# An attention block: the last two products of each score tile placed between those of the next tile

## The diff under test

In the S stage, P5 and P3 of tile t no longer stand behind all four tiles: P5 of tile t stands after P7 of tile t + 1, and P3 of tile t after P6 of tile t + 1. VectorE and ScalarE take their instructions in an order to match; the row maxima of the two halves are now taken in turn, with a semaphore for each half. The operations and their number stay the same.

```diff
@@ -49,11 +49,19 @@
     S_PROD = 28
 
     s_at = {}
-    for t in range(HT):
-        for j, name in enumerate(("P1", "P7", "P2", "P6", "P4")):
-            s_at[name, t] = 5 * t + j
-        s_at["P5", t] = 5 * HT + t
-        s_at["P3", t] = 6 * HT + t
+    S_ORDER = []
+    for t in range(HT + 1):
+        if t < HT:
+            S_ORDER += [("P1", t), ("P7", t)]
+        if t > 0:
+            S_ORDER += [("P5", t - 1)]
+        if t < HT:
+            S_ORDER += [("P2", t), ("P6", t)]
+        if t > 0:
+            S_ORDER += [("P3", t - 1)]
+        if t < HT:
+            S_ORDER += [("P4", t)]
+    s_at = {p: i for i, p in enumerate(S_ORDER)}
 
     x_d = x.rearrange("b (t p) h w -> b p t (h w)", p=P)
     w_parts = qkv_w.rearrange("(s t p) c -> s p t c", s=3, p=P)
@@ -178,7 +186,8 @@
         q3_kept, t_seed, base_copied, tf_done = sem("q3_kept"), sem("t_seed"), sem("base_copied"), sem("tf_done")
         tsum_done, th_done, tl_done = sem("tsum_done"), sem("th_done"), sem("tl_done")
         gp_step, g_step, g_ready = sem("gp_step"), sem("g_step"), sem("g_ready")
-        row_step, ebias_ready, exp_done = sem("row_step"), sem("ebias_ready"), sem("exp_done")
+        row_step = [sem(f"row_step{j}") for j in range(NH)]
+        ebias_ready, exp_done = sem("ebias_ready"), sem("exp_done")
         inv_step, psc_ready = sem("inv_step"), sem("psc_ready")
         ph_done, pl_done = sem("ph_done"), sem("pl_done")
         split_seen, store_seen, stats_seen = sem("split_seen"), sem("store_seen"), sem("stats_seen")
@@ -447,28 +456,33 @@
                 more = not last
                 if more:
                     load_x(b)
-                for t in range(3):
+                s_copy(b, 0)
+                s_p7(b, 0)
+                s_c11(b, 0)
+                s_v(b, 0)
+                for t in (1, 2):
                     s_copy(b, t)
                     s_p7(b, t)
                     s_c11(b, t)
                     s_v(b, t)
+                    s_c12(b, t - 1)
                 if more:
                     x_norm(bn, 0)
-                    x_high(bn, 0)
                 s_copy(b, 3)
                 s_p7(b, 3)
                 if more:
+                    x_high(bn, 0)
+                s_c11(b, 3)
+                if more:
                     x_norm(bn, 1)
-                s_c11(b, 3)
+                s_v(b, 3)
+                s_c12(b, 2)
                 if more:
                     x_high(bn, 1)
-                s_v(b, 3)
-                if more:
                     for c in (2, 3):
                         x_norm(bn, c)
                         x_high(bn, c)
-                for t in range(HT):
-                    s_c12(b, t)
+                s_c12(b, 3)
                 exps(b, 0)
                 exps(b, 1)
                 u_high(b, 0)
@@ -695,17 +709,17 @@
                 first, second = (c21_done, c22_done) if t >= HT else (c11_done, c12_done)
                 wait(dve, first, HT, b, t % HT + 1)
                 wait(dve, second, HT, b, t % HT + 1)
-                v.tensor_reduce(rm[:, t:t + 1], sp[:, t, :], axis=AX.X, op=ALU.max).then_inc(row_step, 1)
+                v.tensor_reduce(rm[:, t:t + 1], sp[:, t, :], axis=AX.X, op=ALU.max).then_inc(row_step[i // HT], 1)
 
             def row_bias(b, j):
 
-                r, c = slice(HT * HALVES[j], HT * HALVES[j] + HT), ROWS * j
+                r = slice(HT * HALVES[j], HT * HALVES[j] + HT)
                 wait(dve, g_ready, 1, b, 1)
-                wait(dve, row_step, NH * ROWS, b, c + HT)
-                v.tensor_tensor(hm[:, r], rm[:, r], gcol[:, r], ALU.add).then_inc(row_step, 1)
-                wait(dve, row_step, NH * ROWS, b, c + HT + 1)
-                v.tensor_tensor(nm[:, r], gcol[:, r], hm[:, r], ALU.subtract).then_inc(row_step, 1)
-                wait(dve, row_step, NH * ROWS, b, c + HT + 2)
+                wait(dve, row_step[j], ROWS, b, HT)
+                v.tensor_tensor(hm[:, r], rm[:, r], gcol[:, r], ALU.add).then_inc(row_step[j], 1)
+                wait(dve, row_step[j], ROWS, b, HT + 1)
+                v.tensor_tensor(nm[:, r], gcol[:, r], hm[:, r], ALU.subtract).then_inc(row_step[j], 1)
+                wait(dve, row_step[j], ROWS, b, HT + 2)
                 v.tensor_scalar(eb[:, r], nm[:, r], esc[:, 0:1], None, ALU.mult).then_inc(ebias_ready, 1)
 
             def inverse(b, j):
@@ -852,30 +866,32 @@
                 if more:
                     norm_b(bn)
                     norm_c(bn)
+                s_c22(b, 0)
                 s_c21(b, 1)
+                row_max(b, 0)
+                row_max(b, 4)
+                s_c22(b, 1)
                 s_c21(b, 2)
+                row_max(b, 1)
+                row_max(b, 5)
+                s_c22(b, 2)
+                s_c21(b, 3)
+                row_max(b, 2)
                 if more:
                     x_low(bn, 0)
-                s_c21(b, 3)
-                if more:
-                    x_low(bn, 1)
-                s_c22(b, 0)
-                row_max(b, 0)
-                s_c22(b, 1)
-                row_max(b, 1)
-                s_c22(b, 2)
-                row_max(b, 2)
                 s_c22(b, 3)
                 row_max(b, 3)
                 row_bias(b, 0)
-                if more:
+                row_max(b, 6)
+                if more:
+                    x_low(bn, 1)
                     x_low(bn, 2)
+                row_max(b, 7)
+                row_bias(b, 1)
+                if more:
                     x_low(bn, 3)
                     key_bias(bn)
                     e_sum(bn, 0)
-                for i in range(HT, MT):
-                    row_max(b, i)
-                row_bias(b, 1)
                 if more:
                     e_sum(bn, 1)
                     e_sum(bn, 2)
@@ -960,32 +976,35 @@
             def s_stage(b, last):
                 bn = nxt(b)
                 wait(pe, tl_done, 7, b, 7)
-                for t in range(HT):
-                    if t == 0:
-                        wait(pe, o_evac, NH * CT, b, 6 - NH * CT)
-                    else:
-                        wait(pe, c11_done, HT, b, t)
-                    s_product(b, t, S_A, D21, "R11", True)
-                    if t < 2:
-                        wait(pe, o_evac, NH * CT, b, 4 + t - NH * CT)
-                    else:
-                        wait(pe, c21_done, HT, b, t - 1)
-                    if t == 1 and not last:
-                        group_means(bn)
-                    s_product(b, t, S_D[t % 2], M3, "E3", True)
-                    wait(pe, p1_copied, HT, b, t + 1)
-                    s_product(b, t, S_A, D11, "R21", False)
-                    s_product(b, t, S_B[t], M2, "E2", False)
-                    if t == 1 and not last:
-                        group_vars(bn)
-                    wait(pe, p7_kept, HT, b, t + 1)
-                    s_product(b, t, S_D[t % 2], D12, "E4", False)
-                for t in range(HT):
-                    wait(pe, v_kept, HT, b, t + 1)
-                    s_product(b, t, S_B[t], M1, "E1", False)
-                for t in range(HT):
-                    wait(pe, c22_done, HT, b, t + 1)
-                    s_product(b, t, S_B[t], M4, "R22", False)
+                for t in range(HT + 1):
+                    if t < HT:
+                        if t == 0:
+                            wait(pe, o_evac, NH * CT, b, 6 - NH * CT)
+                        else:
+                            wait(pe, c11_done, HT, b, t)
+                        s_product(b, t, S_A, D21, "R11", True)
+                        if t < 2:
+                            wait(pe, o_evac, NH * CT, b, 4 + t - NH * CT)
+                        else:
+                            wait(pe, c21_done, HT, b, t - 1)
+                        if t == 1 and not last:
+                            group_means(bn)
+                        s_product(b, t, S_D[t % 2], M3, "E3", True)
+                    if t > 0:
+                        wait(pe, v_kept, HT, b, t)
+                        s_product(b, t - 1, S_B[t - 1], M1, "E1", False)
+                    if t < HT:
+                        wait(pe, p1_copied, HT, b, t + 1)
+                        s_product(b, t, S_A, D11, "R21", False)
+                        s_product(b, t, S_B[t], M2, "E2", False)
+                        if t == 1 and not last:
+                            group_vars(bn)
+                    if t > 0:
+                        wait(pe, c22_done, HT, b, t)
+                        s_product(b, t - 1, S_B[t - 1], M4, "R22", False)
+                    if t < HT:
+                        wait(pe, p7_kept, HT, b, t + 1)
+                        s_product(b, t, S_D[t % 2], D12, "E4", False)
 
             def u_stage(b):
                 if b[0] is None and b[1] == 0:
```

More of the change, by code:

```diff
@@ L460, in one @@
                 if more:
-                    x_norm(bn, 1)
+                    x_high(bn, 0)
                 s_c11(b, 3)
                 if more:
+                    x_norm(bn, 1)
```

(5 more changed lines are left out.)

## What the kernel has to compute

```python
hn = group_norm(x) * gamma + beta            # x: 16 x 512 x 32 x 32, 32 groups
q, k, v = split(einsum('bchw,oc->bohw', hn, qkv_w) + qkv_b)      # each 512 x 1024 per image
attn = softmax(einsum('bnc,bmc->bnm', q, k) / sqrt(512))         # 1024 x 1024 per image
out = einsum('bnm,bmc->bnc', attn, v)
return x + einsum('bchw,oc->bohw', out, proj_w) + proj_b
```

## Where the time went without the edit

| what | before |
|---|---|
| median of 3 runs | 2135.56 us (2135.49 to 2140.22) |
| the profiled execution: time, span | 2139.32 us, 2137.6 us |
| TensorE matmul busy | 1961.7 us, 92% |
| VectorE busy | 1348.3 us, 63% |
| ScalarE busy | 1077.8 us, 50% |
| mean granted TensorE clock | 0.974 |
| chain that ended last, by engine | PE 62%, DVE 23%, issue 7%, DMA 4%, ACT 3% |
| TensorE waits of L949 put down to DVE `ul` L664 | 65.7 us, 45 times |
| TensorE waits of L949 put down to DVE L673 | 31.0 us, 16 times |

### One profiled run, no edit

The page is one execution under the profiler, slowest core; times in us unless marked ns, Lnnn a source line. Parts: engine busy times, 40 slices in busy tenths (PEclk is TensorE's granted clock), DMA queues, the critical chain, the costliest instruction groups (busy, mean ns, idle before and its releaser), DMA issues.

```text
span 2137.6 us, 25233 instructions
## 1 busy us (share of the span) xinstructions
PE 1961.7 (92%) x8810; PEld 874.0 (41%) x8810; DVE 1348.3 (63%) x2178; ACT 1077.8 (50%) x1469; POOL 3.8 (0%) x12
## 2 busy tenths in 40 slices
PE   6488989989898998989989898998989999898998
PEld 3133434434343443434434343443434434343443
DVE  7757485764757557485764757567385764758542
ACT  2447364563626547363563726556263563726443
POOL 0000000000000000000000000000000000000000
PEclk9799999999999999999999999999999999999999
DMA  4014325052341414325052331414325052332314
GB/s 148 0 40 79 118 40 146 13 114 85 65 133 32 111 56 89 109 40 158 1 109 89 72 126 29 119 51 94 105 40 158 9 114 77 70 128 40 94 45 119
DMA packets 316856, 174.42 MB, mean 82 GB/s; under 512 B 273440, under 2 KB 273440, under 8 KB 316704
## 3 DMA queue, kind: packets, MB, share of 16 engines
q1 hardware_dynamic: 306416, 140.54, 27.0%
q10 hardware_dynamic: 10288, 31.99, 4.4%
HBM read 71.84 MB, written 33.55 MB: 49 GB/s over the span
## 4 chain that ended last, share of the span: by engine, by line
PE 62%; DVE 23%; issue 7%; DMA 4%; ACT 3%; DVEq 0%; SPq 0%; ACTq 0%
PE bank L949 10%; PE bank L1057 10%; PE bank L1059 10%; PE bank L1058 10%; PE bank L950 10%; PE bank L951 10%; DVE rm L698 4%; DMA pt<-pq 3%; DVE gacc L622 3%; DVE xl L593 3%; DVE sp L658 2%; DVE pq L722 2%; ACT sp L391 2%; DVE ul L664 1%; DVE el L613 1%
## 5 line engine op out<-in xcount | busy, mean ns | idle before, releaser
L1057 PE MATMUL bank<-pt,uh 128*128 128x512 f16 x1024 | 388.8, 380 | 2.8 <-DMA pt<-pq 2.8
L1058 PE MATMUL bank<-pt,uh 128*128 128x512 f16 x1024 | 388.7, 380 | 0.0
L1059 PE MATMUL bank<-pt,ul 128*128 128x512 f16 x1024 | 388.7, 380 | 0.0
L722 DVE SCALAR_TENSOR_TENSOR pq<-sp,psc,pq 128x1024 f16<-128x1024 f32 x128 | 163.9, 1281 | 154.7 <-ACT pq L399 154.6
L729 DVE SCALAR_TENSOR_TENSOR ob<-bank,cu,ob 128x512 f32<-128x512 f32 x128 | 95.7, 748 | 247.3 <-PE bank L1059 247.3
L399 ACT ACTIVATE pq<-sp,psc 128x1024 f16<-128x1024 f32 x128 | 146.3, 1144 | 131.0 <-DVE psc L717 76.7
L1006 PE MATMUL bank<-bh,xh 128*128 128x512 f16 x512 | 194.2, 379 | 18.3 <-DVE ul L664 18.3
L404 ACT ACTIVATE ob<-ob,obias 128x512 f32<-128x512 f32 x128 | 86.9, 714 | 228.3 <-DMA ob<-in_x 228.3
L949 PE MATMUL bank<-eh,lh 128*128 128x512 f16 x512 | 195.6, 382 | 0.0
L950 PE MATMUL bank<-el,lh 128*128 128x512 f16 x512 | 195.3, 381 | 0.0
L951 PE MATMUL bank<-eh,ll 128*128 128x512 f16 x512 | 195.2, 381 | 0.0
(11 more groups left out here) (150 smaller groups left out, 2977.3 us busy)
## 6 DMA issues: line engine op xcount, KB each, us to landing
ob<-in_x SPq DMA_DIRECT2D x128, 256.0 KB, 3.4
out<-ob SPq DMA_DIRECT2D x128, 256.0 KB, 3.1
xs<-in_x ACTq DMA_DIRECT2D x15, 2048.0 KB, 8.6
sp<-in_L_conv_qkv_w SPq DMA_DIRECT2D x8, 256.0 KB, 7.5
xs<-in_x SPq DMA_DIRECT2D x4, 512.0 KB, 12.1
pt<-pq SPq DMA_TRANSPOSE x128, 4.3
sp<-in_L_conv_proj_w SPq DMA_DIRECT2D x1, 1024.0 KB, 10.9
sp<-in_L_conv_qkv_w SPq DMA_DIRECT2D x1, 1024.0 KB, 14.4
```

The lines of the kernel that those rows point to most:

```text
L722: v.scalar_tensor_tensor(out=pq[i % 2][:, N:2 * N], in0=sp[:, t, :], scalar=psc[:, t:t + 1], in1=pq[i % 2][:, 0:N], op0=ALU.mult, op1=ALU. ...
L1057: mm(dst, uh[:, mt, w], pt[:, mt, m], start=(mt == 0), stop=False)
L1058: mm(dst, uh[:, mt, w], pt[:, MT + mt, m], start=False, stop=False)
L1059: ins = mm(dst, ul[:, mt, w], pt[:, mt, m], start=False, stop=(mt == MT - 1))
```

## A guess before measuring

The prediction took VectorE's arrival at the first reciprocal and TensorE's end of the scores as the bound. Two new TensorE waits (3.5 and 2.5 us) make about 6 us, times 15 batches 90 us: 2225 us, range 2195 to 2250.

## On the chip

New time over old: 1.0539, so slower.

| | before | after |
|---|---|---|
| median | 2137.89 us (2135.49 to 2143.41, 4 runs) | 2254.52 us (2240.88 to 2263.45, 4 runs) |
| ratio, 95% interval | | 1.0539 (1.049 to 1.0589) |
| the profiled execution: time, span | 2139.32, 2137.6 us | 2258.83, 2257.1 us |
| TensorE busy | 1961.7 us | 2010.2 us |
| VectorE busy | 1348.3 us | 1348.5 us |

A forecast was written before the change was run, and what follows sets the result against it.

The forecast's parts named there:

- The first wait of TensorE: P3 of tile 0, behind the variance matmul, needs an addition issued after the variance chain: TensorE stands about 3.5 us.
- the scores end about 6 us later: End of the scores on TensorE: two new waits, about 3.5 and 2.5 us, delay it about 6 us.
- The second wait: P3 of tile 3 needs an addition behind P4's addition, a maximum and a split: some 2.5 us more.
- The prediction's other sum: VectorE, last addition to first reciprocal: fourteen operations, 17 us, and small bias steps bring it about 6 us later.
- The way to the other side: Both waits hidden, four maxima leave VectorE's chain between the sums: 15 times 4.9 us saved, 2062 us; chance of faster 0.06.

The follow-up runs named there:

- the first wait gone: Kernel after, with VectorE's addition of P5 of tile 0 moved before the chain that reads the variance matmul: 2173.79 us, ratio to before 1.0177.
- the wait at the end of the scores cut: Kernel after, with VectorE's addition of P5 of tile 3 put right behind the addition for P4: 2268.84 us, ratio to before 1.0603.

## Review

### Why the prediction was wrong

The main cause of the 116.6 us: P3 of tile 0 (the last of the seven block products, P1 to P7, of the first of four score tiles) needs an addition that VectorE has in its order behind the chain of small operations on the variances of the next image. So TensorE stands 3.3 us in the middle of the scores of 15 of the 16 images, and comes back at half the clock. With that one addition moved ahead of the chain the kernel took 2173.8 us instead of 2254.5: 80.7 us, 69% of the loss.

- Slower was forecast, and the place was right: the whole loss, 8.0 us in an image, lies between the start of the scores and the first reciprocal, and from there to the end of the image nothing changed (72.6 us before and after).
- The first wait of TensorE, that of P3 of tile 0, was sized rightly: 3.5 us forecast, 3.3 measured.
- The step that failed is the sum "the scores end about 6 us later": it added a first wait of 3.5 us and a second of 2.5, and put at nothing what a wait does to TensorE. The granted clock was 1.00 before the first wait and 0.50 behind it, and matmuls that start 0.216 us apart at 2.4 GHz started 0.427 apart (four steps from 1085.07 to 1086.78 us). That costs 1.9 us in an image, in the mean. With 14 extra matmuls put into the wait, and the wait for the addition kept, the slow stretch behind it was gone, and the kernel took 2231.2 us, 23.4 less. The forecast of 2225 us, with 2250 as its upper end, lies 29.5 us under the measured time; the missing term is most of that.
- The Trainium skill ("TensorE: Matmul & The Clock Gate", Wait — 56ns, not 53.3ns?) gives 215.7 and 426.7 ns between the starts of such matmuls at the two levels; this trace agrees, with 0.216 and 0.427 us.
- The second wait, that of P3 of tile 3 at the end of the scores, priced at 2.5 us, cost nothing on top. It was there, 2.35 us, but it is off the path: with it cut to 0.8 us the kernel took 2268.8 us, not less, and TensorE's waits for VectorE in the U stage, right behind the scores, rose from 4.6 to 43.2 us. VectorE sets the time there: from its addition for P4 of tile 3, near the end of the scores, to the first reciprocal of the softmax it has no gap above 0.3 us.
- In its place stood a term that the prediction did not write down: P4 of tile 3 now stands behind six more products (7.8 us), while VectorE's part behind it became only 5.6 us shorter. That net 2 us in an image is most of what is left with the first wait gone, 34.5 us over the kernel before: there the first reciprocal comes 2.0 us later than before in the mean. With P4 of tile 3 put two products earlier as well, the kernel took 2156.2 us, 18.2 over the kernel before of its own run (2137.95 us).
- Added up for one image: 3.3 us of wait, 1.9 us of lower clock behind it, 0.5 us at the start of the scores, 7.8 us of products, less 5.6 us of VectorE's work: 7.9 us, against 8.0 measured. That the forecast's 6 us came as near as it did is luck: the 2.5 us of the second wait, which cost nothing, stood where the net 2 us of the order belonged.
- The prediction's other sum, that VectorE's fourteen operations of 17 us bring it to the first reciprocal about 6 us later, counts them from VectorE's last addition and gives no time for that one, so the 6 us can't be worked out from it. Measured were 8.0.
- The way to the other side, both waits hidden and 2062 us, is refuted: with the first removed and the second cut to 0.8 us the kernel took 2189.8 us. VectorE's work taken forward (5.6 us) doesn't pay for the six products (7.8 us).

What stays open: with the second wait cut as well as the first removed, the kernel took 16.0 us more than with the first removed alone. In the two profiled executions, 17.2 us apart, some 9 lie in front of the first reciprocals, where VectorE has a new gap of 0.6 us, 2 behind them, and 6 in the first and the last image; why the last 8 came isn't shown. Nor is it shown whether the 0.5 us at the start of the scores comes from the change.

### What to carry to other kernels

When products are moved earlier on one engine, look at every wait that they bring along and find what stands in front of its releaser in the other engine's order: an addition of 0.69 us made TensorE stand 3.3 us because a chain that itself waits for TensorE stood before it. Price such a stand of TensorE with the slower matmuls behind it, here 1.9 us on 3.3. And judge the order by the instruction from which the bounding engine runs without a gap: work moved in front of it has to be worth more than the products that delay it.

### What was not expected of the hardware

- A stand of the same length may or may not bring the clock down. TensorE's wait at the end of the scores was 2.35 us in the kernel after and in the kernel with the one addition moved ahead of the chain. Slow matmuls followed it in 10 of 15 images of the first and in 4 of 15 of the second. The wait of 3.3 us was followed by them in all 15 images of the kernel after, and in 13 of 15 with the wait at the end of the scores cut. In the images shown here the matmuls went to 0.63 us each in the first kernel and stayed at 0.38 in the second. TensorE after the wait of 2.35 us, first the kernel after, then the one with the addition moved:

```profile
1110.51 0.39 PE L965 MATMUL bank<-xh,lh 128*128 128x512 f16 x1 [2.35 <-DVE sp L672]
...
1111.52 0.63 PE L966 MATMUL bank<-xl,lh 128*128 128x512 f16 x1
```

```profile
1190.72 0.39 PE L966 MATMUL bank<-xh,lh 128*128 128x512 f16 x1 [2.35 <-DVE sp L672]
...
1191.60 0.38 PE L967 MATMUL bank<-xl,lh 128*128 128x512 f16 x1
```

- A slow stretch is free where TensorE would have waited anyway. In the T stage, where TensorE makes the left factor of the next image's scores, the matmuls slowed in each of 14 images of all seven kernels. Where the slow ones came in front of the wait for VectorE's addition that seeds a PSUM bank there, that wait was 0.72 to 1.15 us and the image took 72.0 or 72.1 us from the first reciprocal to its end. Where they came behind it, the wait was 2.38 to 2.81 us and that part took 73.5 to 74.0, the whole stretch being added. This is why its mean is 72.6 us in some kernels and up to 73.5 in others, with the same instructions.
